# A drain behind the last matmul of a step as TensorE's signal, in an edge perceptron and an edge-score stage

## The edit

In ten steps (five of each stage's, with the look-up's among them four times per group) the increment is taken off the last matmul and put on a drain of TensorE's queue that follows it: perceptron: turn, first product, turn of the hidden layer, second product, count; scores: turn, lean, look-up (once per tile), product, count. In the loops this makes 5 drains per group in the perceptron and 8 in the scores. Nothing else differs.

```diff
@@ perceptron: turn; first_product, turn_hidden, second_product and count likewise
                     for q in range(Q):
                         t.transpose(pSrc[:, q, :], xs[:, u, q, :], k.ident[:, :])
-                        last = t.transpose(pDst[:, q, :], xd[:, u, q, :], k.ident[:, :])
-                    last.then_inc(sm["turned"], 1)
+                        t.transpose(pDst[:, q, :], xd[:, u, q, :], k.ident[:, :])
+                    pe.drain().then_inc(sm["turned"], 1)
...
@@ scores: turn, lean and count in the same manner
@@ scores: look_up
                     t.matmul(look[:, 0:NT], loT[:, u % 2, q, :], rounded[:, :], start=True, stop=False)
-                    t.matmul(look[:, 0:NT], loT[:, u % 2, q, :], rest[:, :], start=False, stop=True).then_inc(sm["looked"], 1)
+                    t.matmul(look[:, 0:NT], loT[:, u % 2, q, :], rest[:, :], start=False, stop=True)
+                    pe.drain().then_inc(sm["looked"], 1)
...
@@ scores: product
                     t.matmul(pQV[:, q, :], xsT[:, u % 2, q, :], w_qv[:, :], start=False, stop=True, skip_group_check=True)
-                    last = t.matmul(pK[:, q, :], xdT[:, u % 2, q, :], w_k[:, :], start=False, stop=True, skip_group_check=True)
+                    t.matmul(pK[:, q, :], xdT[:, u % 2, q, :], w_k[:, :], start=False, stop=True, skip_group_check=True)
                     if q == Q - 1:
-                        last.then_inc(sm["product"], 1)
+                        pe.drain().then_inc(sm["product"], 1)
```

More of the change, by code:

```diff
@@ L1488, in first_product @@
                         t.matmul(to[:, q, :], xsT[:, u % 2, q, :], w1a[:, :], start=False, stop=False, skip_group_check=True)
-                        last = t.matmul(to[:, q, :], xdT[:, u % 2, q, :], w1b[:, :], start=False, stop=True, skip_group_check=True)
-                    last.then_inc(sm["prod1"], 1)
+                        t.matmul(to[:, q, :], xdT[:, u % 2, q, :], w1b[:, :], start=False, stop=True, skip_group_check=True)
+                    pe.drain().then_inc(sm["prod1"], 1)
                 def turn_hidden(i, u):
@@ L1497, in turn_hidden @@
                     for q in range(Q):
-                        last = t.transpose(pT[:, q, :], h[:, u % 2, q, :], k.ident[:, :])
-                    last.then_inc(sm["turned2"], 1)
+                        t.transpose(pT[:, q, :], h[:, u % 2, q, :], k.ident[:, :])
+                    pe.drain().then_inc(sm["turned2"], 1)
                 def second_product(i, u):
@@ L1508, in second_product @@
                     for q in range(Q):
-                        last = t.matmul(to[:, q, :], h1T[:, u % 2, q, :], w2[:, :], start=False, stop=True, skip_group_check=True)
-                    last.then_inc(sm["prod2"], 1)
+                        t.matmul(to[:, q, :], h1T[:, u % 2, q, :], w2[:, :], start=False, stop=True, skip_group_check=True)
+                    pe.drain().then_inc(sm["prod2"], 1)
                 def count(i, u):
@@ L1514, in count @@
                     for q in range(Q):
-                        last = t.matmul(counts[:, 0:NT], hot_lo[:, u % 2, q, :], hot_hi[:, u % 2, q, :], start=False, stop=True, skip_group_check=True)
-                    last.then_inc(sm["tallied"], 1)
+                        t.matmul(counts[:, 0:NT], hot_lo[:, u % 2, q, :], hot_hi[:, u % 2, q, :], start=False, stop=True, skip_group_check=True)
+                    pe.drain().then_inc(sm["tallied"], 1)
                 def body(i, u):
@@ L1811, in lean @@
                     for q in range(Q):
-                        last = t.transpose(pLo[:, q, :], hot_lo[:, u % 2, q, :], ident_b[:, :])
-                    last.then_inc(sm["leant"], 1)
+                        t.transpose(pLo[:, q, :], hot_lo[:, u % 2, q, :], ident_b[:, :])
+                    pe.drain().then_inc(sm["leant"], 1)
                 def look_up(i, u, q):
@@ L1838, in product @@
                     t.matmul(pQV[:, q, :], xsT[:, u % 2, q, :], w_qv[:, :], start=False, stop=True, skip_group_check=True)
-                    last = t.matmul(pK[:, q, :], xdT[:, u % 2, q, :], w_k[:, :], start=False, stop=True, skip_group_check=True)
+                    t.matmul(pK[:, q, :], xdT[:, u % 2, q, :], w_k[:, :], start=False, stop=True, skip_group_check=True)
                     if q == Q - 1:
-                        last.then_inc(sm["product"], 1)
+                        pe.drain().then_inc(sm["product"], 1)
                 def count(i, u):
                     for q in range(Q):
-                        last = t.matmul(next_place[:, 0:NT], hot_lo[:, u % 2, q, :], hot_hi[:, u % 2, q, :], start=False, stop=True,
+                        t.matmul(next_place[:, 0:NT], hot_lo[:, u % 2, q, :], hot_hi[:, u % 2, q, :], start=False, stop=True,
                                         skip_group_check=True)
-                    last.then_inc(sm["counted"], 1)
+                    pe.drain().then_inc(sm["counted"], 1)
                 def body(i, u):
```

## What the kernel has to compute

```python
# first layer
ef = jnp.concatenate([x[source], x[target]], axis=1)
h = jax.nn.leaky_relu(layer_norm(ef @ w1 + b1, g1, be1), SLOPE)
h = jax.nn.leaky_relu(layer_norm(h @ w2 + b2, g2, be2), SLOPE)
h = h * edge_attr[:, None]
out = jax.ops.segment_sum(h, target, num_segments=N)
...
# last layer
q = (node_features @ Wq.T + bq).reshape(N, H, D)
k = (node_features @ Wk.T + bk).reshape(N, H, D)
v = (node_features @ Wv.T + bv).reshape(N, H, D)
scores = jnp.sum(q[src] * k[dest], axis=-1) / jnp.sqrt(jnp.float32(D))
scores = scores + attention_mask
```

## Where the time went without the edit

| | us |
|---|---|
| time, median of 3 runs (lowest to highest) | 6836.5 (6830.35 to 6838.76) |
| span of the profiled execution | 8108.8 |
| TensorE busy | 4744.2 (59%) |
| TensorE weight loads | 3751.7 (46%) |
| VectorE busy | 4205.1 (52%) |
| ScalarE busy | 2487.9 (31%) |
| GpSimd busy | 4263.8 (53%) |

### Its profile

One profiled execution on the slowest core, in us unless ns is written; L12 is line 12 of the kernel. 1 busy time (PEld: TensorE's weight loads), 2 busy tenths in 40 slices (PEclk: granted clock), 3 DMA queues, 4 the chain that ended last, 5 costly groups with the idle time before them and its releaser, 6 DMA issues. The chain is left out here.

```text
span 8108.8 us, 130531 instructions
## 1 busy us (share of the span) xinstructions
PE 4744.2 (59%) x26165; PEld 3751.7 (46%) x26166; DVE 4205.1 (52%) x13751; ACT 2487.9 (31%) x6182; POOL 4263.8 (53%) x4642
## 2 busy tenths in 40 slices
PE   4666666688688654468676574444444444416557
PEld 2454555577577554357554453223232332315445
DVE  4666666365255346435375485444444444465438
ACT  1455555356420331142042192111111111102129
POOL 6666660035645566566566644555455545427740
PEclk7777778998799765678787596666666666657669
DMA  1222224678598678657554293111111111113348
GB/s 47 65 65 64 65 62 143 215 283 319 172 313 278 200 225 281 204 180 246 154 170 130 84 311 96 50 50 48 46 50 45 51 48 50 43 50 109 86 130 293
DMA packets 616838, 1119.27 MB, mean 138 GB/s; under 512 B 124786, under 2 KB 133392, under 8 KB 616336
## 3 DMA queue, kind: packets, MB, share of 16 engines
q1 hardware_dynamic: 299984, 547.66, 20.4%
q10 hardware_dynamic: 183456, 334.05, 12.1%
q0 software_dynamic: 133280, 236.29, 11.4%
HBM read 675.98 MB, written 441.55 MB: 138 GB/s over the span
## 5 line engine op out<-in xcount | busy, mean ns | idle before, releaser
L520 PE MATMUL agg_bank<-agg_msgs,agg_onehot 128*128 x7840 | 1417.0, 339 | 822.9 <-DVE agg_onehot L465 439.0
L520 PEld LDWEIGHTS agg_bank<-agg_msgs,agg_onehot 128*128 128x128 f32 x7840 | 1249.3, 242 | 1021.2 <-issue 1017.1
L465 DVE TENSOR_TENSOR agg_onehot<-iota,rel 128x512 f32<-128x512 f32 x1176 | 809.9, 689 | 1002.7 <-PE agg_bank L520 337.7
L383 POOL DMA_INDIRECT agg_msgs<-near,agg_rows x784 | 793.9, 1013 | 514.0 <-PE agg_bank L520 234.2
L383 POOL DMA_INDIRECT agg_msgs<-y,agg_rows x784 | 803.1, 1024 | 426.8 <-issue 212.7
L1774 POOL DMA_INDIRECT by_source<-score_line,score_places x392 | 393.5, 1004 | 803.2 <-issue 803.2
L1823 PE MATMUL score_look<-score_rounded,score_loT 128*128 128x392 bf16 x392 | 178.0, 454 | 752.8 <-DVE score_rest L1965 350.5
L1454 POOL DMA_INDIRECT mlp_xs<-in_x,mlp_rows x392 | 406.6, 1037 | 259.9 <-issue 128.7
L564 ACT ACTIVATE agg_kept<-agg_bank 128x512 f32<-128x512 f32 x294 | 175.5, 597 | 1158.3 <-PE agg_bank L520 766.1
L380 POOL DMA_INDIRECT agg_weight<-weights,agg_rows x392 | 415.4, 1060 | 170.9 <-issue 103.7
L562 ACT ACTIVATE agg_kept<-agg_bank,inv_root 128x128 f32<-128x128 f32 x784 | 226.8, 367 | 890.2 <-PE agg_bank L520 619.7
(11 more groups left out here) (355 smaller groups left out, 11925.7 us busy)
## 6 DMA issues: line engine op xcount, KB each, us to landing
sums<-agg_kept ACTq DMA_DIRECT2D x490, 256.0 KB
agg_first<-start ACTq DMA_DIRECT2D x196, 256.0 KB
agg_first<-y ACTq DMA_DIRECT2D x196, 256.0 KB
messages<-mlp_m SPq DMA_DIRECT2D x98, 256.0 KB
agg_first<-in_x ACTq DMA_DIRECT2D x98, 256.0 KB
agg_msgs<-messages SPq DMA_DIRECT2D x98, 256.0 KB
l_z<-sums SPq DMA_DIRECT2D x98, 256.0 KB
x<-l_o POOLq DMA_DIRECT2D x98, 256.0 KB
```

The costliest lines, as they stand in the source:

```text
L383: pool.indirect_dma_start(msgs[:, j, :], None, table[:, :], bass.IndirectOffsetOnAxis(ap=rows[:, third, j:j + 1], axis=0)).then_inc(sm[f"g ...
L465: nc.vector.tensor_tensor(onehot[:, j, :, :], k.iota[:, 0:P].unsqueeze(1).to_broadcast([P, Q, P]), k.rel[:, ds(i * (4 * Q) + j * Q, Q)].un ...
L520: t.matmul(bank[:, column[q], :], onehot[:, j, q, :], messages[:, slot[q], :], start=False, stop=True, skip_group_check=True)\
```

## Expected

GpSimd's indirect transfers were taken to bound both stages. The drains' 1.3 us per group would be absorbed in each, leaving a few us at each stage's fill and end: 6,841 us, range 6,826 to 6,900.

## Timing with the edit

New time over old: 1.0036, so close to no change.

| | before | with the change |
|---|---|---|
| median, us (lowest to highest, 5 runs each) | 6838.76 (6830.35 to 6843.9) | 6860.78 (6847.2 to 6882.95) |
| ratio, 95% interval | | 1.0036 [1.0023, 1.005] |
| span of the profiled execution, us | 8108.8 | 6845.6 |

The kernel is slower by 0.36%, 22 us. The profiled execution of the kernel before was stretched by 1,272 us, so its spans cannot be set against those of after.

A forecast was written before the change was run, and what follows sets the result against it.

The forecast's parts named there:

- GpSimd's indirect transfers pace both stages before: Perceptron and edge scores: GpSimd sets the pace, 15.3 us per round in the scores, about 10.2 us per group in the perceptron.
- The idle 14.78 us before a scatter: Score stage, GpSimd: idle time put down to the profiled execution, which was 1,272 us longer than a timed one.
- A drain costs 0.15 to 0.3 us, 0.25 in the sum: Both stages, TensorE: estimated cost per added drain, unhidden matmul tail plus signal; 0.25 us used for each counted drain.
- The 0.16 us of tail: TensorE: matmul tail no longer hidden by a drain, from transposes starting 0.11 us apart and lasting 0.27 us each.
- "The signal itself": TensorE: a drain's signalling, added to the 0.16 us tail to reach 0.15 to 0.3 us per drain; no separate size.
- Of the eight drains in the scores those behind the turning and the count fall into a wait, and the lean's and the look-ups' lie on VectorE's path: Score stage: turning's and count's drains fall where TensorE waits anyhow; lean and four look-ups cost 5 x 0.25 = 1.3 us.
- 12.6 + 1.3 = 13.9 us, under 15.3: Score stage, per group: VectorE's 12.6 us plus 1.3 us of drains stays under GpSimd's 15.3 us round, so absorbed.
- In the perceptron the drains are absorbed, 9.2 us under 10.2: Perceptron, per group: TensorE's 7.9 us plus 1.3 us for five drains gives 9.2, under GpSimd's 10.2 us for eight gathers.
- The strongest way to slower, all 13 drains counting in full, 6,980 us: Both stages: TensorE and VectorE's loop paces the timed run; every drain counts, 130 to 250 us; no chance of its own.
- The likeliest case, within 0.2%: Whole kernel: time changes by no more than 0.2% either way, chance 0.58.

## Looking back

### Why the prediction was right about the bound and wrong about the sum

The main cause of the measured +0.36% is this: in the score stage the drains together lengthen the loop of TensorE and VectorE beyond GpSimd's round of transfers, and the stage changes its pacemaker. Measured in two undisturbed traces, a round went from 15.43 to 15.77 us, the stage from 1521.0 to 1554.7 us, 33.7 us for 98 rounds, and GpSimd's idle time before its scatters from 127.5 to 165.4 us. A second trace with the same code in this stage, with the score stage's drains alone, had a round of 16.20 us and a stage of 1601.5 us, so the size of the loss varies. With the score stage's drains alone the kernel took 6867.66 us, 29 us more than the 6838.96 of the unchanged one; with the perceptron's alone it took 6817.64, 21 us less. The change, with both, is 22 us slower; the two parts sum to 7, and the spread of the runs with drains in the scores (6840 to 6923 us) is wide enough to hide the difference.

- **GpSimd's indirect transfers pace both stages before.** Right. In the unchanged kernel GpSimd's idle time in the score stage is its own issue gap of 0.30 us nearly throughout, and TensorE stands 5.34 us between its count and its next turn, where it waits for gathers. The idle 14.78 us before a scatter was rightly put down to the stretched execution: such idle time came to 803.2 us there and to 127.5 us in the undisturbed trace.
- **A drain costs 0.15 to 0.3 us, 0.25 in the sum.** Too small, and this is the first step that failed. The 0.16 us of tail was read from transposes at the higher clock (granted clock 1.00 from 6013 to 6015 us). At the lower clock (1.2 GHz) a look-up with its product took 1.93 us of TensorE and takes 2.38 with the drain, 0.45 more: the tail of the matmul is no longer hidden (0.30), and the float32 product behind it has lost the weight load that ran beside the look-up (0.15). At the full clock (2.4 GHz) the same pair takes 1.18 us without and 1.33 us with the drain. The Trainium skill, "TensorE: Matmul & The Clock Gate", section "Step-by-step: what each phase is for", says that the next tile's weights load while this tile's matmul runs; the trace agrees, and shows the load 0.61 us behind the start of the look-up's matmul where a drain stands between them and 0.00 us without one.
- **"The signal itself" adds to it.** By 0.02 us at most: VectorE started 0.57 us behind the start of the last matmul before and 0.59 us with the drain. Nearly all that is lost is lost by TensorE's next instructions. The Trainium skill, "Perfetto Trace Analysis", section "Tensor Engine Instruction (MATMUL, LD_WEIGHTS)", says that a matmul's own increment comes only once PSUM has acknowledged all its bytes; by that its signal waits for the same tail as the drain's, and these two numbers agree.
- **Of the eight drains in the scores those behind the turning and the count fall into a wait, and the lean's and the look-ups' lie on VectorE's path.** The part on the wait held: with the change TensorE still waits 271.7 us in 89 rounds, 3.05 us in each, for VectorE's one-hot tiles, between its turning and its lean. The drain behind the product was put at nothing without a reason. With drains behind the look-ups alone the kernel took 6838.17 us, no loss, and with all but those 6821.99 us, no loss in the score stage either; only both kinds together exceed the slack. (These two were timed on another chip than the kernel with the score stage's drains alone; the unchanged kernel took 6836.82 us there and 6839.36 us here.) The stretch from the fourth look-up to the count, which holds the product's drain, is 0.99 us without drains, 1.55 with the look-ups', 1.24 with the others and 1.99 with all. What the lean's and the product's drains add to the loop is open.
- **12.6 + 1.3 = 13.9 us, under 15.3.** The sum failed at both terms. 12.6 us was read off one round whose last two look-ups ran at the higher clock. With all the drains, and GpSimd seldom in the way, rounds range from 13.8 to 17.8 us, 15.8 in the mean. With all drains, a round whose four look-ups ran at the lower clock took 16.9 us, the others 14.9. This goes with the scatter: the kernel with drains in the score stage alone ran between 6840 us (its highest mean granted clock, 0.813) and 6923 us (its lowest, 0.805), the unchanged one between 6825 and 6851, and its times hardly follow its clock. A stage that GpSimd paces hardly feels TensorE's clock; one that TensorE's loop paces does.
- **In the perceptron the drains are absorbed, 9.2 us under 10.2.** Absorbed, yes, but the time fell: with drains there alone the kernel took 6817.64 us, ratio 0.9973 [0.9963, 0.9984]. GpSimd's last gather came at 1049.8 instead of 1059.5 us. No wait became shorter; GpSimd's own instructions did, 802.0 us instead of 811.8. All four traces with these drains show it (799.5 to 802.0), the three undisturbed ones without do not (811.7 to 812.6; the stretched one had 806.1). Those 10 us are shown, the rest of the 21 us is not; between single executions of one kernel the other stages differ by as much.
- Why GpSimd's instructions become shorter is not shown. I take it that they meet VectorE's at other moments: the Trainium skill, "GPSIMD Engine Reference", section "1. Specifications", has the SBUF interfaces of the two shared, with contention when VectorE runs in a 2-port mode or reads two SBUF inputs. No run here moved that by itself.
- **The strongest way to slower, all 13 drains counting in full, 6,980 us.** Its own 130 to 250 us make 6,967 to 7,087 on 6,836.5, so 6,980 stood near their lower end. It did not come about, but its mechanism, TensorE's loop as the pacemaker, did, in one of the two stages and by its margin only. The time, 6860.78 us, lies in the range of 6,826 to 6,900, but not by the forecast's reasoning, which had both stages absorb the drains: it is what two unforeseen effects of opposite sign left, a score stage that became slower and a perceptron that became faster. The likeliest case, within 0.2%, was wrong.

### What to carry to other kernels

A drain's price on TensorE is not in its signal, which comes as early as the matmul's own increment, but behind it: the next weight load starts 0.61 us behind the start of the last matmul instead of together with it, and the next matmul with it (at 1.2 GHz). That costs 0.15 us (at 2.4 GHz) to 0.45 us (at 1.2 GHz) for each drain between a look-up and the product behind it; an increment on the last matmul costs none of it. When an engine off the bound gets more work, compare its mean round over both clock levels, not one good round, with the bound's, and add up all the extra work: two kinds of drains that each left a stage as it was cost it 34 us together here.

### What was not expected of the hardware

- A second drain, directly behind the first, takes 0.07 us of TensorE's queue (2.45 against 2.38 us per look-up and product, at 1.2 GHz).
- GpSimd's indirect transfers and small copies in the perceptron became shorter when TensorE's queue alone was changed: its copies of row numbers took 0.35 us in the mean before and 0.26 us with the drains, though GpSimd waited for TensorE there for less than 1 us in all.
- A profiled execution can be 19% longer than a timed one of the same kernel (8108.8 and 6838.76 us), with idle stretches of 14 to 17 us in it; another of the same kernel was 6822.9 us.
